# Dividing the probabilities by their sums ahead of the transposes in a five-layer attention kernel

**Trace summary.** How to read it: one execution, slowest core, us unless ns; L and a number is a source line. 1 busy time by engine, 2 the same in 40 slices (tenths; PEclk the granted TensorE clock), 3 DMA queues, 4 the chain that set the end, 5 groups by cost and what they waited for, 6 DMA issues and landing times. The chain is left out here.

```text
span 1949.9 us, 36612 instructions
## 1 busy us (share of the span) xinstructions
PE 1749.3 (90%) x12657; PEld 1457.7 (75%) x12657; DVE 1074.6 (55%) x2936; ACT 968.1 (50%) x2552; POOL 291.9 (15%) x256
## 2 busy tenths in 40 slices
PE   4999999848999999799985899999999489999997
PEld 3777787737999999659974677777776377888885
DVE  5666666545322233124434777887887356666654
ACT  3656556534222222123224777777776156556553
POOL 3111112012222222000001001110111411111100
PEclk9999999979999999999995999999999689999999
DMA  6545554443100110123226344434432355555552
GB/s 206 158 145 162 166 175 147 130 146 108 33 32 32 45 50 24 67 74 119 97 78 180 87 99 101 106 67 103 102 86 49 136 167 166 164 162 158 162 146 82
DMA packets 129371, 220.15 MB, mean 113 GB/s; under 512 B 12589, under 2 KB 47882, under 8 KB 129290
## 3 DMA queue, kind: packets, MB, share of 16 engines
q1 hardware_dynamic: 129290, 219.09, 37.6%
HBM read 153.96 MB, written 65.08 MB: 112 GB/s over the span
## 5 line engine op out<-in xcount | busy, mean ns | idle before, releaser
L505 ACT ACTIVATE l_Pb<-ps,l_negmax 128x256 f32<-128x256 f32 x512 | 235.6, 473 | 205.7 <-DVE l_negmax L630 205.7
L607 DVE COPY l_PTb<-ps 128x512 f32<-128x512 f32 x256 | 176.4, 689 | 275.1 <-PE ps L843 274.9
L843 PEld LDWEIGHTS ps<-ident,l_Pb 128*128 128x128 f32 x2048 | 223.1, 142 | 104.9 <-issue 91.0
L843 PE MATMUL ps<-ident,l_Pb 128*128 128x128 f32 x2048 | 283.5, 282 | 1.3 <-ACT l_PTb L490 1.3
L502 ACT ACTIVATE l_Pb<-l_Pb,l_negmax 128x256 f32<-128x256 f32 x512 | 218.6, 497 | 94.3 <-DVE l_negmax L625 93.7
L793 PE MATMUL ps<-l_xT,l_wq 128*128 128x256 f32 x1152 | 217.5, 310 | 19.8 <-DVE l_E L682 6.1
L1146 PE MATMUL ps<-mlp_xT,mlp_w 128*128 128x256 f32 x1536 | 189.5, 286 | 6.7 <-DVE mlp_xT L1090 4.4
L1146 PEld LDWEIGHTS ps<-mlp_xT,mlp_w 128*128 128x128 f32 x1536 | 188.7, 195 | 8.0 <-DVE mlp_xT L1090 4.8
L793 PEld LDWEIGHTS ps<-l_xT,l_wq 128*128 128x128 f32 x1152 | 168.1, 200 | 33.2 <-DVE l_E L682 12.7
L625 DVE CUSTOM_DVE_ANT_0 l_Pb<-ps,l_maskN 128x256 f32<-128x256 f32 x512 | 187.1, 420 | 1.0 <-issue 0.9
L1161 PE MATMUL ps<-mlp_w,mlp_gT 128*128 128x512 f32 x768 | 179.6, 393 | 4.7 <-DVE mlp_gT L1108 4.7
(11 more groups left out here) (165 smaller groups left out, 2389.9 us busy)
## 6 DMA issues: line engine op xcount, KB each, us to landing
split<-l_E SPq DMA_DIRECT2D x64, 512.0 KB, 2.6
l_st<-split SPq DMA_DIRECT2D x128, 256.0 KB
l_cin<-in_ctx SPq DMA_DIRECT2D x32, 512.0 KB, 5.2
l_st<-split SPq DMA_DIRECT2D x128, 128.0 KB
hidden<-l_xo SPq DMA_DIRECT2D x24, 512.0 KB, 3.2
l_xin<-hidden SPq DMA_DIRECT2D x24, 512.0 KB, 4.4
l_xres<-hidden SPq DMA_DIRECT2D x24, 512.0 KB, 4.9
l_qst<-split SPq DMA_DIRECT2D x96, 128.0 KB
```

Source lines behind the costliest of these rows:

```text
L505: last = nc.scalar.activation(Pb[:, t, h], ps[:, B_A + t, (h % 2) * S:(h % 2 + 1) * S], ACT.Exp, bias=negmax[:, t, h:h + 1], accum_out=sum ...
L607: nc.vector.tensor_copy(PTb[:, sp_[1] % 2, 1, 2 * p:2 * p + 2, :], ps[:, B_PT + 1, :].rearrange("p (h s) -> p h s", h=2)).then_inc(sem["dv ...
L843: last = nc.tensor.transpose(ps[:, B_PT + kt, hh * S + t * P:hh * S + (t + 1) * P], Pb[:, t, 2 * p + hh, kt * P:(kt + 1) * P], ident[:])
```

**Old kernel.**

| what | before |
|---|---|
| time, median of 3 runs | 1952.2 us (1951.64 to 1953.46) |
| profiled execution: its time, its span | 1952.07 us, 1949.9 us |
| PE busy in the span | 1749.3 us (90%) |
| DVE busy | 1074.6 us (55%) |
| ACT busy | 968.1 us (50%) |
| POOL busy | 291.9 us (15%) |
| in l0, 192 to 240 us: PE, DVE, ACT, POOL busy of 48 us | 46.34, 30.57, 29.38, 8.78 us |
| granted TensorE clock in that stretch | 1.00 |
| chain that ended last, by engine | PE 15%, DVE 2%, ACT 1%, DMA 1%, issue 1% |

**Computes.**

```python
q = (layer_norm(x) @ q_w + q_b)        # 16 heads of 32
k, v = ctx @ k_w + k_b, ctx @ v_w + v_b
attn = softmax(where(mask, q @ k.T / sqrt(32), min))
out = (attn @ v)                        # heads side by side: 256 x 512
hidden = out @ cproj_w + cproj_b + x
```

**Change tried.** In the stages with 16 heads (`NORM`), VectorE takes the reciprocal of the sums of a pair of heads and scales the probabilities in SBUF, before TensorE transposes them. The head outputs then come out divided, with heads and features on the partitions, which is the layout of the operand of the output projection: ScalarE copies them straight to the high half of `yT`, VectorE takes the low half. The turns to `y` and back are gone. The output projection runs in four parts, one for each step's operand, over both token tiles. TensorE's wait ahead of the next step's head outputs changes from ScalarE's copy to VectorE's low half. Both output additions are made at the end of step 2. GpSimd's work for the norm is laid out by step.

```diff
+    NORM = not GQA
...
+    if NORM:
+        T_BANK = {("O", 0): 1, ("O", 1): 2, ("V", 0): 1, ("x", 0): B_QK, ("x", 1): 2, ("V", 1): 1, ("c", 0): 2, ("c", 1): 1}
...
+        def scaled_step(vf, vb, g, p):
+            now, before = back_step(vf, vb, g, 2), back_step(vf, vb, g, 3)
+            if p:
+                return None if now is None else (*now, p - 1)
+            return None if before is None else (*before, NPAIR - 1)
...
 ScalarE, last slot of a step:
                             act.wait_ge(sem["pe_pv"], (vb * STEPS + g) + 1)
-                            if g:
+                            if NORM:
+                                if O:
+                                    if g < KC - 1:
+                                        act.wait_ge(sem["pe_ok"], vo * (KC - 1) + (g + 1))
+                                    else:
+                                        act.wait_ge(sem["pe_T"], item_no(v, u, ("O", TT - 1)) + 1)
+                                nc.scalar.activation(yT[:, HI, g], ps[:, B_OT, 0:S], ACT.Copy).then_inc(sem["act_ot"], 1)
...
 VectorE, each slot, after the low halves of q and k and ahead of the maxima:
+                        sc = scaled_step(vf, vb, g, p) if NORM else None
+                        if sc is not None:
+                            reciprocals(*sc)
...
-                    if O and g in (1, 2):
+                    if O and not NORM and g in (1, 2):
                         add_output(v, u, vo, g - 1)
+                    if O and NORM and g == 2:
+                        for t in range(TT):
+                            add_output(v, u, vo, t)
...
+            def reciprocals(b, g, p):
+                n = pair_no(b, g, p)
+                dve.wait_ge(sem["act_exp"], unit(b, g, 2 * p + 1) + 1)
+                nc.vector.reciprocal(rcpP[:, :, 2 * p:2 * p + 2], sums[:, g, :, 2 * p:2 * p + 2]).then_inc(sem["dve_rc"], 1)
+                dve.wait_ge(sem["dve_rc"], n + 1)
+                for t in range(TT):
+                    for h in (2 * p, 2 * p + 1):
+                        last = nc.vector.tensor_scalar(Pb[:, t, h], Pb[:, t, h], rcpP[:, t, h:h + 1], None, ALU.mult)
+                last.then_inc(sem["p_scaled"], 1)
+
             def divide(v, u, vb, g):
+                if NORM:
+                    dve.wait_ge(sem["act_ot"], (vb * STEPS + g) + 1)
+                    nc.vector.tensor_tensor(yT[:, LO, g], ps[:, B_OT, 0:S], yT[:, HI, g], ALU.subtract).then_inc(sem["dve_yl"], 1)
+                    return
...
+            O_SLOTS = [(0, 0), (1, 0), (1, 1), (2, 0)]
+            def output_part(v, u, vo, k):
+                pe.wait_ge(sem["dve_yl"], vo * STEPS + (k + 1))
+                for t in range(TT):
+                    if k == 0:
+                        bank_free(v, u, ("O", t))
+                    for m, (a, b) in enumerate(PAIRS):
+                        last = nc.tensor.matmul(ps[:, T_BANK["O", t], :], yT[:, a, k, t * P:(t + 1) * P], wo[:, b, k, :],
+                                                start=(k == 0 and m == 0), stop=(k == KC - 1 and m == len(PAIRS) - 1))
...
 TensorE, head_outputs, first slot of a step:
-                    wait(pe, sem["act_ot"], vb * STEPS + g)
+                    wait(pe, sem["dve_yl" if NORM else "act_ot"], vb * STEPS + g)
...
 TensorE, ahead of the transposes of a pair:
-                                pe.wait_ge(sem["act_exp"], unit(b, gg, 2 * p + 2))
+                                if NORM:
+                                    pe.wait_ge(sem["p_scaled"], pair_no(b, gg, p) + 1)
+                                else:
+                                    pe.wait_ge(sem["act_exp"], unit(b, gg, 2 * p + 2))
...
-                        if O and g == 0 and p == 0:
+                        if O and g == 0 and p == 0 and not NORM:
                             pe.wait_ge(sem["dve_T"], ahead(v, u) - (2 if nxt(v - 1) else 0))
                             turn(v, u, "y", y)
...
-                        if O and g in (1, 2):
+                        if O and NORM and (g, p) in O_SLOTS:
+                            output_part(v, u, vo, O_SLOTS.index((g, p)))
+                        if O and not NORM and g in (1, 2):
...
-                    if B and g < 3:
+                    if B and g < 3 and not NORM:
                         turn_outputs(v, u, vb, g)
```

More of the change, by code:

```diff
@@ L186, in attention_phase @@
         PTb = al.sb("PTb", [P, 2, TT, HS, S])
-        OTs = al.sb("OTs", [P, BANK])
-        y = al.sb("y", [P, TT, D])
+        OTs = None if NORM else al.sb("OTs", [P, BANK])
+        y = None if NORM else al.sb("y", [P, TT, D])
         xres = al.sb("xres", [P, TT, D])
@@ L195, in attention_phase @@
         rcp2 = al.sb("rcp", [P, 2, 16])
+        rcpP = rcp2[:, 0, 0:TT * HS].rearrange("p (t h) -> p t h", t=TT)
         dummy = al.sb("dummy", [P, UNITS + 1])
@@ L211, in attention_phase @@
                   "dve_bs dve_mv pool_ve pool_rs dve_xn pool_g pool_b pool_res dve_rc dve_pbs dve_pmv "
-                  "eps_set pool_pve pool_prs dve_pxn pool_pg pool_out ones_done dve_mask").split():
+                  "eps_set pool_pve pool_prs dve_pxn pool_pg pool_out ones_done dve_mask p_scaled dve_yl pe_ok").split():
             sem[n] = al.sem(n)
@@ L278, in back_step, with pair_no @@
             return None if b is None else (b, gg)
+        def scaled_step(vf, vb, g, p):
[3 more added lines that the diff above has]
+            return None if before is None else (*before, NPAIR - 1)
+        def pair_no(b, g, p):
+            return b * (STEPS * NPAIR) + (g * NPAIR + p)
         def unit(b, g, i):
@@ L371, in body @@
                 if B:
-                    sp.wait_ge(sem["dve_T"], item_no(v, u, ("O", 1) if O else ("BT", 0)) + 1)
+                    if O or not NORM:
+                        sp.wait_ge(sem["dve_T"], item_no(v, u, ("O", 1) if O else ("BT", 0)) + 1)
                     sp.dma_start(xres[:], rows_of(x_in, vb)).then_inc(sem["xres_in"], 16)
@@ L409, in norm_rows, with norm_rstd, norm_gain, norm_bias @@
                     nc.gpsimd.tensor_tensor(norm[:, t], norm[:, t], rows["b"][:], ALU.add).then_inc(sem["pool_b"], 1)
+            def norm_rstd(n):
+                pool.wait_ge(sem["dve_mv"], n * TT + TT)
+                nc.gpsimd.tensor_tensor(veps[:], mv[:, :, 1], eps[:], ALU.add).then_inc(sem["pool_ve"], 1)
+                pool.wait_ge(sem["pool_ve"], n + 1)
+                nc.gpsimd.tensor_tensor(rstd[:], veps[:], c["half"][:, 0:TT], ALU.pow).then_inc(sem["pool_rs"], 1)
+            def norm_gain(n, t):
+                pool.wait_ge(sem["dve_xn"], n * TT + (t + 1))
+                nc.gpsimd.tensor_tensor(norm[:, t], norm[:, t], rows["g"][:], ALU.mult).then_inc(sem["pool_g"], 1)
+            def norm_bias(n, t):
+                pool.wait_ge(sem["pool_g"], n * TT + (t + 1))
+                nc.gpsimd.tensor_tensor(norm[:, t], norm[:, t], rows["b"][:], ALU.add).then_inc(sem["pool_b"], 1)
+            def body_scaled(v, vf, vb, vo, u):
+                for g in range(STEPS):
+                    for p in range(NPAIR):
+                        if outp(v) and "ob" in rows and g == 0:
+                            if p == 0:
+                                pool.wait_ge(sem["xres_in"], vo * 16 + 16)
+                            nc.gpsimd.tensor_tensor(xres[:, p], xres[:, p], rows["ob"][:], ALU.add).then_inc(sem["pool_res"], 1)
+                        if nxt(v) and (g, p) == (1, 0):
+                            norm_rstd(vf + 1)
+                        if nxt(v) and g >= 2:
+                            norm_gain(vf + 1, g - 2) if p == 0 else norm_bias(vf + 1, g - 2)
             if has_ln:
@@ L434, in body @@
                         nc.gpsimd.tensor_tensor(xo[:, t], xo[:, t], rows["b"][:], ALU.add).then_inc(sem["pool_out"], 1)
-            bodies(pool, body)
+            bodies(pool, body_scaled if NORM else body)
         @block.scalar
@@ L482, in body @@
                             act.wait_ge(sem["pe_pv"], (vb * STEPS + g) + 1)
-                            if g:
+                            if NORM:
[5 more added lines that the diff above has]
+                                nc.scalar.activation(yT[:, HI, g], ps[:, B_OT, 0:S], ACT.Copy).then_inc(sem["act_ot"], 1)
+                            elif g:
                                 act.wait_ge(sem["pe_T"], item_no(v, u, ("BT", g - 1)) + 1)
-                            nc.scalar.activation(OTs[:, 0:L["ot"]], ps[:, B_OT, 0:L["ot"]], ACT.Copy).then_inc(sem["act_ot"], 1)
+                            if not NORM:
+                                nc.scalar.activation(OTs[:, 0:L["ot"]], ps[:, B_OT, 0:L["ot"]], ACT.Copy).then_inc(sem["act_ot"], 1)
                         if sp_ is not None:
@@ L755, in _ @@
             NM = len(PAIRS) * KC
+            O_SLOTS = [(0, 0), (1, 0), (1, 1), (2, 0)]
[7 more added lines that the diff above has]
+                                                start=(k == 0 and m == 0), stop=(k == KC - 1 and m == len(PAIRS) - 1))
```

(5 more changed lines are left out.)

**Outcome.** Change in run time: +9.4%.

The changed kernel takes 2138.0 us (median of 4 runs, 2126.1 to 2138.7) against 1951.9 us (1950.1 to 1953.5): 1.094 times the time, interval 1.090 to 1.098. It is 186 us slower.

A forecast was written before the change was run, and what follows sets the result against it. TensorE was taken to set the pace in the 16-head stages (busy 46.34 of 48 us); net 6 us a batch, 96 us, less some 11 us, gave 1952 + 85 = about 2037 us; predicted 2035 us, 1990 to 2070.

The forecast's parts named there:

- The new wait: Head outputs of the next step wait for VectorE's low half: 1.5 us, 2.9 us from step 2 to 3, 5.9 us a batch.
- The four scalings: VectorE's scalings of 256 elements ahead of the low half: about 0.27 us each, 1.1 us together.
- The sum of a batch: Waits of 5.9 us, 1.4 us saved by transposes, 1.5 us paid for output projection: net 6 us slower a batch.
- Net: 6 us a batch: Loss per batch in the 16-head stages, 96 us over 8 batches in two stages.
- the value product gives time enough: After step 3 the value product was to cover VectorE's low half, so no wait was counted there.
- The gain: 16 transposes removed a batch, 2.2 us; six lie ahead of the new waits and give nothing, which leaves 1.4 us.
- a quarter of the output projection: Moves from ahead of a wait into step 0 and costs 1.5 us there.
- The 11 us taken off for the ends of the stages: Guessed saving at the stages' shorter ends, where no division and turn stand ahead of the last projection: some 11 us.

The follow-up runs named there:

- both edits: The changed kernel with the low half ahead of the scalings and GpSimd's gain, bias and residual additions in the 16-head stages on 8 of 512 columns: 1996.6 us.

**Why the prediction had the right sign and less than half the size.**

**Main cause.** The change makes TensorE wait for VectorE's low half of the head outputs before it writes the next step's, and in VectorE's order this low half stands behind the new scalings and the maxima, in step 2 behind both output additions too. With only this low half moved ahead of the scalings, the same work took 2051.5 us instead of 2138.0: 86.5 of the 186 us. Two things made the loss bigger: GpSimd holds up the scalings (with its work cut to 8 of 512 columns on top, 1996.6 us, another 55 us), and TensorE's clock falls behind the waits (with 12 useless transposes put in the wait, 2093.8 us, 44 us less than the change; this overlaps with the other two). The last 44 us are still there with both edits, and are told below.

**The new wait: right, in place and size.** The prediction said that VectorE reaches the low half 1.5 us too late from step 0 to 1 and 1 to 2 and 2.9 us from step 2 to 3, 5.9 us a batch, 94 us for 16 batches. The trace has 1.67, 1.62 and 2.86 us, and 92.6 us in total. The four scalings were taken as 1.1 us, at half of a 512-element one each (0.27 us), and took 1.14 us. This size came out by some luck: a single one takes 0.35 us, but four in a row overlap.

**The sum of a batch: wrong.** "Net: 6 us a batch" took this wait as the only one and TensorE's own work, beside the removed transposes, as unchanged. A batch in l0 grew from 45.4 to about 59 us, 14 us. The term for TensorE's clock was missing: its busy time rose by 45 us, although 256 transposes were gone, which are worth 35 us (1.09 us for eight), so the same work took about 80 us more (an estimate, as matmul ends are modelled). The trace shows why: after waits of 1.14 and 1.67 us, 4.3 us of work ran at a granted clock of 0.50. The kernel with idle transposes in the wait, 44 us faster, confirms that this costs time.

**The other waits of TensorE: missed.** The prediction dismissed step 3 with "the value product gives time enough". For the low half that holds, but the second value product itself waits for the first one's bank, which VectorE empties only behind the scalings and the maxima: 30.5 us in the two stages, against 10.4 before, and 22.2 with each scaling cut to 8 of 256 columns. TensorE's waits for the exponentials grew by 11 us; with GpSimd's work cut to 8 columns they were back at 4.3 us, as before the change.

**GpSimd: missed.** The prediction took a scaling's time as the same everywhere. Beside GpSimd's gain and bias of the norm four of them took 3.83 us. The Trainium skill, "SBUF — State Buffer", section "Who interferes with whom", says that VectorE in a mode that uses both ports, which `tensor_scalar` can enter, and GpSimd block each other: whoever issues first has the shared ports for its whole instruction. The trace agrees: the scalings ended after GpSimd's last one, and with GpSimd's instructions cut to 8 columns none took more than 367 ns.

**The gain: smaller than said.** Apart from the wait, the prediction had 1.4 us a batch saved by removed transposes and 1.5 us paid for a quarter of the output projection, 0.1 us more in all. With the low half moved, GpSimd's work cut and the clock back at 1.00 in most of l0, a batch took 48.1 us instead of 45.4, 2.7 us more, and the kernel 1996.6 us, 44 us above the kernel before. Of the 2.7 us, 1.5 are the longer wait for the first value tile. For the rest, a removed transpose gave nothing where TensorE then stood waiting for the low halves of q and k: this wait grew from 6.1 to 35.6 us, and stayed at 33.7 to 36.1 us whatever was done to the scalings and to GpSimd. Whether the 44 us would go with cheaper scalings is open: cutting them to 8 of 256 columns left 226 of 348 ns of each, and that kernel, with the low half ahead and GpSimd's full work, took 1993.4 us. The 11 us taken off for the ends of the stages were a guess, and no run takes them apart.

**What to carry to other kernels.**

When a release moves to another engine, place it in that engine's program order and add up all that stands ahead of it; a last place behind new work is a wait for the bottleneck even if the engine is idle a third of the time. Where the bottleneck is TensorE, price such waits twice: the wait itself, and the work behind it at a lower clock. A removed instruction gives time only where its engine does not then wait for something else: look at what it waits for next. Before work is put on VectorE with source and result in SBUF, see what GpSimd does at that time.

**What the runs showed of the hardware that was not expected.**

- Short waits were enough to lower the clock: in none of the 50 waits for the low half was TensorE idle for more than 2.9 us, yet after 1.14 and 1.67 us the granted clock of the next 4.3 us was 0.50. With 12 transposes ahead of a wait of 1.45 us, the work behind it ran at the full rate. The length of one wait does not decide it: with the low half moved alone, TensorE waited 2.11 us ahead of the twelve matmuls of the second value product and these took 4.61 us; with GpSimd's work cut too, it waited the same 2.11 us and they took 3.02 us.
- GpSimd held up the scalings even at 8 columns, here with the low half moved: four scalings of 128x8 still took 2.84 us beside GpSimd's residual additions, and 0.63 us elsewhere:

```profile
215.11 2.84 DVE L757 TENSOR_SCALAR l_Pb<-l_Pb,l_rcp 128x8 f32<-128x8 f32 x4
215.39 2.54 POOL L450 TENSOR_TENSOR l_xres<-l_xres,l_row 128x512 f32<-128x512 f32 x2 [23.88 <-DMA l_xres<-in_x]
```

- Most of a scaling is a fixed cost: 226 ns at 8 columns, 348 ns at 256, 539 ns at 512 (the last with two operations).
